# Turning y and x1 by DMA transposes instead of on TensorE, with the W_out product one chunk later

## The chip, the cores and the metric

The kernel runs on one core of a Trainium2 chip. The metric is device time in microseconds (us) of one execution. The profile is of one execution on the same kind of chip; its times are us from the start of the span unless marked ns.

## What is computed

The input u has 4 sequences of 1024 tokens with 512 features. The reference is one layer of a state-space mixer and one feed-forward layer, each followed by a residual sum and a layer norm.

```python
zxbcdt = u @ W_in.T                                  # z 1024, xBC 1280, dt 16 columns
xBC = silu(conv4(xBC) + conv_b)                      # x 1024, B 128, C 128
dt = softplus(dt + dt_bias)
y_diag = einsum(M, xc)                               # M = (C B^T) * L * dt inside a chunk
y_off  = einsum(C, prev, exp(dA_cs))                 # from the state carried by a scan
y  = y_diag + y_off + Dp * xc
yg = y * silu(z)
yg = yg * rsqrt(mean(yg * yg) + EPS)
x  = layernorm(u + (yg * norm_w) @ W_out.T)          # x1 in the kernel
out = layernorm(x + ffn(x))                          # ternary W_up, W_gate, W_down, hidden 2048
```

## The kernel before, in words

The 4096 tokens are cut into 8 tiles (t = 0 to 7) of 512 tokens, and each tile into 4 chunks (c = 0 to 3) of 128; k = 4 t + c counts the chunks. Two tiles make a sequence. Operands that need more than 16 bits are split into a high and a low half in float16, and a product is then the sum of three (W_in, W_out) or two (feed-forward) products.

A tile has two phases. In the first, the mixer steps (`mix`, 13 of them) project ten blocks of channels (`xp`, L558), convolve them, turn them to tokens (`tr`, L611) and work out dt and the decays; between them stand the up, gate and down products of the tile before (`up`, L736; `down`, L745). In the second, the loop over chunks goes through state products (`y_state`, `new_state`), the product with the masked decays (`y_chunk`, L692), the gate z of the next chunk (`gate`, L558), its decays (`decay`, L660, exponentials L1310, mask L1026), and the last down products of the tile before (`ffn_last`).

What the change touches is the way from y to x1T. y of a chunk (128 tokens x 1024, float32) is gated (L1064), squared and summed on ScalarE (`rms`, L1319, the square itself is thrown away), its inverse root is made on GpSimd (L1460, L1461), ScalarE scales y in place (`rms_scale`, L1325), TensorE turns it in eight 128 x 128 blocks into two banks (`turn_y`, L704), ScalarE writes the high half of yT (L1333) and VectorE the low half (L1074). 24 products with W_out (`project`, L715) follow; VectorE adds the residual `res` (L1088), statistics follow (L1079, L1080, L1467 to L1469), ScalarE normalises x1 (`x1_norm`, L1339), TensorE turns it in four blocks (`turn_x1`, L726), and ScalarE (L1347) and VectorE (L1100) write the halves of x1T, which the up products of the tile read.

The order on each engine comes from a plan. `phase2` and the lists around it make one list of steps (PLAN); each step's due time is the sum of LENGTH of the steps before it (in us, TensorE work only); each engine sorts its own steps by that time plus a lag by name (LAG, and LAG0 for the start). So a step's place differs from engine to engine, and every engine works its list in order and waits on semaphores. SP (SyncE) issues all transfers, in order too: loads of uT, of the residual (L1548), small copies for the decays (L1541) and stores (L1552). PSUM has two rings of four banks: psM and psF. `keep_warm` (L551) issues products whose result nobody reads, with counts from WARM.

yT has one buffer, which lies over the mixer's cs buffers; zs2 (silu of z) has two slots, by parity of the chunk; x1T has one buffer.

## Time and profile before

| | us |
|---|---|
| median of 3 runs | 1745.38 |
| lowest and highest | 1744.13, 1745.70 |
| the profiled execution's own time | 1743.44 |
| span of its profile | 1742.2 |
| busy TensorE, VectorE, ScalarE, GpSimd | 1616.6, 1169.2, 734.3, 339.2 |
| mean granted TensorE clock | 0.971 |

The span runs from the first to the last instruction of the profiled execution. Busy time is the time in which an engine had at least one instruction; the ends of matmuls are modelled, so neighbours overlap a little, and the time that one costs the stream is read from one start to the next. A row of a group ends with the idle time of the engine before its instructions and what ended it. Tile by tile the pattern repeats about every 200 us from tile 1 on.

### The profile page before, as it was taken

The page shows a single profiled execution, that of the slowest core. Times are in us where ns is not written, and L with a number is a line of the kernel's source. Part 1 is how long each engine was busy: PE and PEld are TensorE (multiplying, and loading weights), DVE is VectorE, ACT ScalarE, POOL GpSimd, SP SyncE. Part 2 cuts the span into 40 slices and gives each one's busy share as a digit, 9 for nine tenths or more (in the row PEclk, how much of TensorE's full clock was granted, in tenths as well). Part 3 has the DMA queues.
Part 4 walks back from the last instruction along what each step waited for, and adds up shares of the span by engine and source line. Part 5 has one row for each costly group of instructions (what it writes and reads, how often), then busy time and mean ns, then how long its engine had stood idle before and what let it go on. Part 6 is the DMA issues. An engine that isn't in the chain of part 4 may idle for free.

```text
span 1742.2 us, 22244 instructions
## 1 busy us (share of the span) xinstructions
PE 1616.6 (93%) x8370; PEld 860.4 (49%) x8370; DVE 1169.2 (67%) x2051; ACT 734.3 (42%) x1159; POOL 339.2 (19%) x415
## 2 busy tenths in 40 slices
PE   5658899999999999999999999999999999999898
PEld 3445545555444554455444555455544554455443
DVE  6755757766856677577766768676775668656444
ACT  5765644335433454334533345334533345333322
POOL 1003400242001410143001420033100340024200
PEclk9769999999999999999999999999999999989899
DMA  7132100000000000001000000000000000000000
GB/s 255 38 121 79 55 1 1 20 25 31 1 14 18 19 25 1 14 19 43 1 14 7 25 31 1 14 19 19 25 1 13 25 13 1 14 1 25 13 0 24
DMA packets 26634, 46.47 MB, mean 27 GB/s; under 512 B 8608, under 2 KB 9120, under 8 KB 25504
## 3 DMA queue, kind: packets, MB, share of 16 engines
q1 hardware_dynamic: 26528, 45.06, 7.7%
q8 instruction: 66, 1.08, 0.3%
q14 instruction: 40, 0.33, 0.1%
HBM read 36.26 MB, written 8.39 MB: 26 GB/s over the span
## 4 chain that ended last, share of the span: by engine, by line
PE 67%; DVE 11%; ACT 7%; POOL 4%; issue 4%; DVEq 0%; ACTq 0%; POOLq 0%
PE psF L736 24%; PE psM L558 15%; PE psF L745 10%; PE psM L715 5%; PE psM L692 3%; PE psF L715 3%; POOL S L1445 2%; PE psM L611 1%; PE psM L704 1%; DVE st L1079 1%; DVE work L1026 1%; PE psF L660 1%; DVE x L1088 1%; ACT work L1251 1%; ACT work L1319 1%
## 5 line engine op out<-in xcount | busy, mean ns | idle before, releaser
L736 PE MATMUL psF<-x1T,Wup 128*128 128x512 f16 x1024 | 243.5, 381 | 3.9 <-DVE work L1108 2.5
L736 PE MATMUL psF<-x1T,Wgate 128*128 128x512 f16 x1024 | 241.9, 379 | 0.0
L558 PE MATMUL psM<-uTs,Win 128*128 128x512 f16 x960 | 222.8, 385 | 8.2 <-DVE Win L848 7.3
L745 PE MATMUL psF<-Wdown,hid 128*128 128x512 fp8e4 x1024 | 228.7, 379 | 0.4 <-DVE hid L1118 0.4
L558 PE MATMUL psM<-Win,uTs 128*128 128x512 f16 (+1 forms) x1152 | 198.9, 322 | 1.5 <-issue 1.4
L1118 DVE TENSOR_TENSOR hid<-work,hid 128x512 f16<-128x512 f32 x128 | 97.7, 764 | 143.4 <-ACT hid L1355 143.4
L957 DVE SCALAR_TENSOR_TENSOR work<-work,cw 128x512 f32<-128x512 f32 x240 | 179.8, 749 | 5.7
L1364 ACT ACTIVATE work<-psF,wsc 128x512 f32<-128x512 f32 x128 | 88.0, 688 | 222.5 <-PE psF L736 211.9
L1428 POOL TENSOR_TENSOR work<-xtok,dts 128x1024 f32<-128x1024 f32 x28 | 53.3, 1903 | 575.5 <-ACT xtok L1270 575.5
L736 PEld LDWEIGHTS psF<-x1T,Wgate 128*128 128x128 fp8e4 x1024 | 100.3, 98 | 121.0 <-issue 0.4
L736 PEld LDWEIGHTS psF<-x1T,Wup 128*128 128x128 fp8e4 x1024 | 99.9, 98 | 120.5 <-DVE work L1108 5.4
L745 PEld LDWEIGHTS psF<-Wdown,hid 128*128 128x128 f16 x1024 | 100.0, 98 | 120.1 <-issue 3.4
L558 PEld LDWEIGHTS psM<-uTs,Win 128*128 128x128 f16 x960 | 94.0, 99 | 121.1 <-issue 18.2
L1007 DVE SCALAR_TENSOR_TENSOR work<-work,psM 128x512 f32<-128x512 f32 x64 | 44.0, 687 | 148.5 <-ACT work L1299 148.5
L692 PEld LDWEIGHTS psM<-work 128*128 128x128 f32 x1024 | 126.9, 200 | 22.9 <-issue 19.2
L692 PE MATMUL psM<-work 128*128 128x64 f32 x1024 | 127.1, 281 | 10.7 <-DVE work L1026 6.3
L558 PEld LDWEIGHTS psM<-Win,uTs 128*128 128x128 f16 x1152 | 89.0, 101 | 89.8 <-issue 17.3
L715 PE MATMUL psM<-Wout,work 128*128 128x512 f16 x576 | 128.2, 379 | 0.0
L1355 ACT ACTIVATE hid<-work 128x512 f16<-128x512 f32 x128 | 79.9, 625 | 67.5 <-DVE work L1114 66.2
L1445 POOL TENSOR_TENSOR S<-S,dec 128x1024 f32<-128x1024 f32 x24 | 48.4, 2015 | 269.3 <-PE psM L671 168.2
L1108 DVE SCALAR_TENSOR_TENSOR work<-work,psF 128x512 f32<-128x512 f32 x128 | 87.1, 680 | 16.6 <-ACT work L1364 16.6
L1339 ACT ACTIVATE x<-x,st 128x512 f32<-128x512 f32 x32 | 26.0, 812 | 169.5 <-POOL st L1469 169.5
(208 smaller groups left out, 2270.4 us busy)
## 6 DMA issues: line engine op xcount, KB each, us to landing
uTf<-in_uT SPq DMA_DIRECT2D x8, 1024.0 KB, 5.5
res<-in_u SPq DMA_DIRECT2D x32, 256.0 KB, 2.7
out_y<-x SPq DMA_DIRECT2D x32, 256.0 KB, 2.0
hid<-in_W_inT SPq DMA_DIRECT2D x4, 512.0 KB, 8.4
work<-in_W_inT SPq DMA_DIRECT2D x1, 2048.0 KB, 9.5
hid<-in_W_upT SPq DMA_DIRECT2D x2, 1024.0 KB, 6.4
hid<-in_W_gateT SPq DMA_DIRECT2D x2, 1024.0 KB, 5.5
hid<-in_W_downT SPq DMA_DIRECT2D x2, 1024.0 KB, 5.4
```

The source lines that it names most:

```text
L558: i = mm(bank, w if channels_out else x, x if channels_out else w, start=(kd == 0 and wi == ui), stop=(kd == KD - 1 and wi == 1))
L692: i = mm(bank[:, (h - w * HW) * HD:(h - w * HW + 1) * HD], Lm[:, h, :], xdt[:, h * HD:(h + 1) * HD], start=True, stop=True)
L715: i = mm(bank[:, :], yT[:, yi * XT + x, :], Wout[:, wi, x, :], start=(x == 0 and yi == wi), stop=(x == XT - 1 and yi == 1))
L736: ins = mm(bank[:, :], Wm[:, kd, e * P:(e + 1) * P], x1T[:, i, kd, :], start=(kd == 0 and i == 0), stop=(kd == KD - 1 and i == 1))
L745: ins = mm(bank[:, :], hid[:, i, n, c * P:(c + 1) * P], Wdown[:, h * EH + n, :], start=(n == 0 and i == 0), stop=(n == EH - 1 and i == 1))
L957: ins = v.scalar_tensor_tensor(acc[:, r, :], pre[:, s, 1 + tap:1 + tap + T], cw[:, ct, tap:tap + 1], acc[:, r, :], ALU.mult, ALU.add)
L1108: v.scalar_tensor_tensor(fp[:, b, :], fth[:, b, :], 1.0, Ub[:, :], ALU.add, ALU.mult).then_inc(sem["ff_p"], 1)
L1118: v.tensor_tensor(hid[:, 1, e % EH, :], fh[:, b, :], hid[:, 0, e % EH, :], ALU.subtract).then_inc(sem["hid_lo"], 1)
L1355: act(hid[:, 0, e % EH, :], fh[:, e % 2, :], ACT.Copy).then_inc(sem["hid_hi"], 1)
L1364: act(fth[:, e % 2, :], bank_of["up", t, e][:, :], ACT.Tanh, scale=UP_T).then_inc(sem["ff_tanh"], 1)
L1428: g.tensor_tensor(heads(xs, H), heads(xtok[:, c, :], H), dts[:, 8, ch].unsqueeze(2).broadcast_to([P, H, HD]), ALU.mult).then_inc(sem["xs_d ...
L1445: g.tensor_tensor(heads(S[:, :], H), heads(S[:, :], H), dec[:, 2, c * H:(c + 1) * H].unsqueeze(2).broadcast_to([P, H, HD]), ALU.mult).then ...
```

## The change

y is normalised straight into float16 halves on the token side: ScalarE writes the high half (the factor 1024 now sits in the root), VectorE the low half, both into the slot of zs2 that the chunk's gate has just been read from (`y16`). One DMA transpose, issued by SP, turns both halves (128 x 2048) into yT. x1 is split in the same way into a new tile `x16` (128 x 1024) and turned by one DMA transpose into x1T. TensorE's transposes and their banks go. In the plan, the product with W_out of chunk c - 1 stands behind y of chunk c, x1 is normalised and turned later, and that of the last chunk stands between steps of the next tile. LAG, LAG0 and WARM have new numbers.

```diff
+        x16 = sb("x16", [P, 2, D], F16)
...
+        y16 = zs2[:, :, :].rearrange("p s n -> p (s n)").bitcast(F16).rearrange("p (s i n) -> p s i n", s=2, i=2)
...
-                if c:
-                    plan.append(("x1_norm", t, c - 1))
                 if ahead and c < 3:
                     plan.append(("u_scale", t + 1, c))
-                if last:
-                    spare(early)
-                plan.append(("y_chunk", t, c, 0))
+                plan += [("y_chunk", t, c, 0), ("y_chunk", t, c, 1), ("rms", t, c), ("rms_scale", t, c), ("turn_y", t, c)]
                 if c:
-                    plan.append(("turn_x1", t, c - 1))
-                plan += [("y_chunk", t, c, 1), ("rms", t, c), ("rms_scale", t, c)]
+                    plan.append(("project", t, c - 1))
+                    if c + 1 < NC:
+                        plan.append(("res", t, c + 1))
                 spare(filler, 2 if c >= NC - 2 else 1)
                 if last:
-                    spare(early, 2)
+                    spare(early, 3)
                 else:
                     plan += [("cb", t, c + 1), ("gate", t, c + 1, 0)]
                 if done is not None and f < NC:
                     plan.append(("ffn_last", done, f))
-                plan.append(("turn_y", t, c))
...
+                if c:
+                    plan += [("x1_norm", t, c - 1), ("turn_x1", t, c - 1)]
                 spare(filler)
                 if ahead and c == NC - 2:
                     plan.append(("u_split", t + 1))
-                plan.append(("project", t, c))
                 spare(filler)
-                if c + 2 < NC:
-                    plan.append(("res", t, c + 2))
-            spare(early)
-            plan.append(("x1_norm", t, NC - 1))
-            spare(early)
-            plan.append(("turn_x1", t, NC - 1))
+            plan.append(("project", t, NC - 1))
+            spare(early, 2)
+            plan += [("x1_norm", t, NC - 1), ("turn_x1", t, NC - 1)]
             return plan + filler
...
+            "PE": dict(cb=1.1, cs=0.4, dec=-5.2, decay=-1.8, down=1.1, dt_first=-2.6, ffn_last=-1.4,
+                gate=-1.3, new_state=0.4, project=-1.3, tr=-2.1, turn_x1=6.5, turn_y=-0.1, u_scale=-1.3, up=0.2,
+                y_chunk=-4.1, y_state=-2.8),
...
+            "SP": dict(ffn_store=-4.2, load_uT=-19.5, res=-1.0, turn_x1=1.1, turn_y=-3.3),
...
-        WARM = {'wsum': 12, 'tr': 0, 'y_state': 1, 'new_state': 0, 'y_chunk': 0, 'turn_y': 0, 'turn_x1': 2}
+        WARM = {'wsum': 1, 'tr': 9, 'y_state': 0, 'new_state': 0, 'y_chunk': 0, 'turn_y': 0, 'turn_x1': 3}
...
             def project_out(t, c):
                 k = NC * t + c
                 pe.wait_ge(sem["wout_lo"], XT)
+                pe.wait_ge(sem["yT_in"], 16 * (k + 1))
...
             def up(t, e):
                 pe.wait_ge(sem["ffn_ready"], 1)
-                pe.wait_ge(sem["x1T_lo"], NC * (t + 1))
+                pe.wait_ge(sem["x1T_in"], 16 * NC * (t + 1))
...
             def turn_y(t, c):
                 k = NC * t + c
-                for w in range(2):
...
+                hi, lo = (y16[:, c % 2, i, :] for i in range(2))
+                ve.wait_ge(sem["y_hi"], k + 1)
+                v.scalar_tensor_tensor(lo, y, st[:, t % 2, c, 1:2], hi, ALU.mult, ALU.subtract).then_inc(sem["y_lo"], 1)
...
             def turn_x1(t, c):
                 k = NC * t + c
...
+                ve.wait_ge(sem["x1_hi"], k + 1)
+                v.scalar_tensor_tensor(x16[:, 1, :], x1[:, c, :], NORM_GAIN, x16[:, 0, :], ALU.mult,
+                                       ALU.subtract).then_inc(sem["x1_lo"], 1)
...
-                se.wait_ge(sem["y_gate"], 2 * (k - 2) + 2)
+                se.wait_ge(sem["yT_in"], 16 * (k - 1))
...
             def rms_scale(t, c):
                 k = NC * t + c
                 se.wait_ge(sem["rms_r"], k + 1)
-                act(y, y, ACT.Copy, scale=st[:, t % 2, c, 1:2]).then_inc(sem["y_norm"], 1)
...
+                se.wait_ge(sem["y_ss"], k + 1)
+                act(y16[:, c % 2, 0, :], y, ACT.Copy, scale=st[:, t % 2, c, 1:2]).then_inc(sem["y_hi"], 1)
...
+                se.wait_ge(sem["x1_norm"], k + 1)
+                se.wait_ge(sem["x1T_in"], 16 * k)
+                act(x16[:, 0, :], x1[:, c, :], ACT.Copy, scale=NORM_GAIN).then_inc(sem["x1_hi"], 1)
...
+            def turn_y(t, c):
+                k = NC * t + c
+                sy.wait_ge(sem["y_lo"], k + 1)
+                sy.wait_ge(sem["po_full"], k)
+                if c == 0:
+                    sy.wait_ge(sem["cs_done"], 2 * t + 2)
+                nc.sync.dma_start_transpose(yT[:, :, :], y16[:, c % 2, :, :].rearrange("p i n -> p (i n)")).then_inc(
+                    sem["yT_in"], 16)
+
+            def turn_x1(t, c):
+                k = NC * t + c
+                sy.wait_ge(sem["x1_lo"], k + 1)
+                sy.wait_ge(sem["gate_full"], ET * t)
+                sy.wait_ge(sem["wout_lo"], XT)
+                nc.sync.dma_start_transpose(
+                    x1T[:, :, :, c * P:(c + 1) * P].rearrange("p i k n -> p (i k) n"),
+                    x16[:, :, :].rearrange("p i n -> p (i n)")).then_inc(sem["x1T_in"], 16)
```

## Rows read from the trace of the kernel before

**Rows 1.** The page's head: span, and busy time of each engine.

```profile
span 1742.2 us, 22244 instructions
PE 1616.6 (93%) x8370; PEld 860.4 (49%) x8370; DVE 1169.2 (67%) x2051; ACT 734.3 (42%) x1159; POOL 339.2 (19%) x415
```

**Rows 2.** Busy us by stretch: length, PE, PEld, DVE, ACT, POOL, granted clock, DMA.

```profile
75.00:100.00 25.00, 10.69 (x51) 10.16 (x52) 10.02 (x18) 15.54 (x24) 3.76 (x2) 0.61 0.23 76
...
772.80:796.90 24.10, 23.33 (x123) 13.39 (x123) 16.29 (x27) 8.71 (x14) 10.95 (x14) 1.00 0.08 22
900.00:925.00 25.00, 25.00 (x121) 11.84 (x120) 12.85 (x18) 7.30 (x12) 3.76 (x2) 1.00 0.08 23
1625.00:1650.00 25.00, 17.13 (x90) 9.79 (x88) 10.00 (x17) 6.88 (x10) 6.36 (x13) 0.87 0.03 11
```

**Rows 3.** TensorE groups by form: busy us, mean ns, idle before and releaser.

```profile
L704 PE MATMUL psM<-ident,work 128*128 128x128 f32 x192 | 26.1, 281 | 16.7 <-ACT work L1325 16.7
...
L726 PE MATMUL psM<-ident,x 128*128 128x128 f32 x96 | 15.3, 282 | 10.0 <-ACT x L1339 10.0
...
L704 PE MATMUL psF<-ident,work 128*128 128x128 f32 x64 | 9.6, 298 | 12.8 <-ACT work L1325 12.8
...
L726 PE MATMUL psF<-ident,x 128*128 128x128 f32 x32 | 5.4, 295 | 5.0 <-ACT x L1339 5.0
```

**Rows 4.** TensorE's timeline over one chunk of tile 3: start, length, work.

```profile
772.76 0.66 PE L726 MATMUL psM<-ident,x 128*128 128x128 f32 x4 [0.54 <-ACT x L1339]
773.25 1.90 PE L692 MATMUL psM<-work 128*128 128x64 f32 x16
...
781.03 1.04 PE L704 MATMUL psM<-ident,work 128*128 128x128 f32 x8
781.90 0.39 PE L644 MATMUL psM<-CTt,BT 128*128 128x128 f32 x2
...
785.58 5.34 PE L715 MATMUL psM<-Wout,work 128*128 128x512 f16 x24
790.76 1.88 PE L671 MATMUL psM<-S,CTt 128*128 128x512 f32 x4
...
796.86 0.66 PE L726 MATMUL psM<-ident,x 128*128 128x128 f32 x4 [0.77 <-ACT x L1339]
```

**Rows 5.** TensorE's timeline around the last chunk of tile 7.

```profile
1628.51 1.90 PE L692 MATMUL psM<-work 128*128 128x64 f32 x16
...
1635.43 1.09 PE L704 MATMUL psF<-ident,work 128*128 128x128 f32 x8 [1.57 <-ACT work L1325]
1637.60 6.65 PE L715 MATMUL psF<-Wout,work 128*128 128x512 f16 x24 [1.07 <-DVE work L1074]
1648.28 1.11 PE L726 MATMUL psF<-ident,x 128*128 128x128 f32 x4 [4.03 <-ACT x L1339]
1650.81 1.46 PE L736 MATMUL psF<-x1T,Wup 128*128 128x512 f16 x3 [1.42 <-DVE x1T L1100]
```

**Rows 6.** TensorE's timeline in tile 0, second phase.

```profile
136.09 2.84 PE L551 MATMUL psM<-ident,ones 128*128 128x128 f32 x24
...
166.14 1.94 PE L704 MATMUL psM<-ident,work 128*128 128x128 f32 x8 [4.57 <-ACT work L1325]
...
216.76 1.94 PE L704 MATMUL psF<-ident,work 128*128 128x128 f32 x8 [5.80 <-ACT work L1325]
```

**Rows 7.** ScalarE and VectorE by form: splits of float32 in SBUF into float16 halves.

```profile
L1164 ACT ACTIVATE uTs<-uTf,sc 128x1024 f16<-128x1024 f32 x16 | 17.6, 1163 | 0.0
...
L819 DVE SCALAR_TENSOR_TENSOR uTs<-uTf,sc,uTs 128x1024 f16<-128x1024 f32 x16 | 19.8, 1279 | 0.0
```

**Rows 8.** DMA issues: size of one, median us from issue to landing.

```profile
res<-in_u SPq DMA_DIRECT2D x32, 256.0 KB, 2.7
...
hid<-in_W_downT SPq DMA_DIRECT2D x2, 1024.0 KB, 5.4
...
heads_to<-cs_to SPq DMA_DIRECT2D x96, 4.0 KB, 1.7
```

More of the change, by code:

```diff
@@ L386, in build @@
         LENGTH = dict(xp=2.6, tr=0.5, dt_first=0.9, cs=0.9, dec=0.2, up=3.45, down=3.45, ffn_last=3.45, gate=2.6, cb=0.2, decay=1.75,
-                      y_state=1.75, new_state=1.75, y_chunk=1.75, turn_y=0.9, project=5.2, turn_x1=0.45)
+                      y_state=1.75, new_state=1.75, y_chunk=1.75, project=5.2)
         LAG = {
-            "ALL": dict(cb=5.1, decay=0.1, dt_first=-0.1, new_state=0.2, turn_y=-0.4, xs=3.2, y_state=1.0),
-            "PE": dict(cb=1.4, dec=-0.4, decay=-2.3, down=0.1, dt_first=0.6, gate=0.1, new_state=-0.3,
-                tr=-2.2, turn_y=0.5, u_scale=-2.7, up=0.1, y_state=-1.6),
@@ L392, in build @@
-            "DVE": dict(cb=1.8, dec=0.4, decay=-0.6, dt_first=0.5, dt_second=5.3, new_state=2.1,
-                project=1.9, scale_z=-7.0, turn_x1=-0.1, turn_y=0.9, u_scale=-2.5, xdt=-0.9, y_chunk=1.1,
-                y_state=-2.1),
-            "ACT": dict(conv=3.3, decay=-0.6, ffn_store=2.1, gate=1.4, rms=-1.4, tr=-1.0, turn_y=0.2,
-                u_split=-0.4, up=-0.2, x1_norm=-0.8, xp=0.7),
-            "POOL": dict(ffn_last=1.9, new_state=-1.2, project=6.5, rms=-1.0, xs=-9.2),
-            "SP": dict(res=-2.8, turn_x1=2.0, turn_y=2.0),
+            "ALL": dict(cb=4.5, decay=-1.1, down=0.5, dt_first=-0.6, dt_second=1.4, ffn_last=1.1,
+                ffn_store=0.6, gate=1.7, load_uT=23.6, new_state=-2.8, res=-2.6, rms_scale=0.1, scale_z=-10.3,
+                silu=-0.3, tr=4.3, turn_x1=0.5, u_scale=0.3, u_split=1.2, xdt=-0.2),
@@ new lines, in build @@
+            "PE": dict(cb=1.1, cs=0.4, dec=-5.2, decay=-1.8, down=1.1, dt_first=-2.6, ffn_last=-1.4,
+                gate=-1.3, new_state=0.4, project=-1.3, tr=-2.1, turn_x1=6.5, turn_y=-0.1, u_scale=-1.3, up=0.2,
+                y_chunk=-4.1, y_state=-2.8),
+            "DVE": dict(cb=0.4, cs=1.5, cs_split=5.8, dec=1.3, decay=-0.5, dt_first=1.6, dt_second=6.5,
+                project=4.5, scale_z=-4.5, silu=0.4, turn_y=2.0, u_scale=1.9, u_split=0.9, up=2.6, xdt=-1.7,
+                y_chunk=-3.2, y_state=-2.1),
@@ L409, in build @@
-            "SP": dict(ffn_store=1.9, res=-15.0, turn_x1=2.9),
+            "ALL": dict(cb=0.2, dt_first=2.4, dt_second=0.2, ffw1_abs=0.8, ffw2_abs=-1.6, ffw2_round=-0.1,
+                gate=2.5, inz=-0.5, new_state=5.7, project_1=1.3, scale_z=0.2, u_scale=0.7, xs=-0.7),
+            "PE": dict(cb=0.2, dec=-0.3, decay=-1.0, dt_first=-7.7, ffw0_round=-0.5, ffw2_abs=14.1,
+                ffw2_round=2.2, inx=16.3, new_state=-0.8, outw=0.1, tr=-0.4, y_chunk=0.4, y_state=-3.1),
+            "DVE": dict(conv=-1.6, decay=-2.1, dt_second=-1.1, ffw1_abs=-4.1, ffw2_abs=4.6, ffw2_round=-0.1,
+                inx=1.4, inz=0.2, new_state=-2.1, scale_z=1.3, u_scale=1.8, u_split=-0.1, xdt=-2.3,
+                y_chunk=-1.0, y_state=-1.9),
@@ L433, in key @@
                 lag, what = LAG0 if start else LAG, name(*step)
+                if start and len(step) > 2:
+                    time += LAG0["ALL"].get(f"{what}_{step[2]}", 0.0) + LAG0[engine].get(f"{what}_{step[2]}", 0.0)
                 return time + lag["ALL"].get(what, 0.0) + lag[engine].get(what, 0.0)
@@ L517, in build @@
                 hold(psM, "yc", k, a[2])
-            elif what == "turn_y":
-                hold(psF if last else psM, "yt", k, 0)
-                hold(psF if last else psM, "yt", k, 1)
             elif what == "project":
                 hold(psF if last else psM, "po", k)
-            elif what == "turn_x1":
-                hold(psF if last else psM, "xt", k)
             elif what == "up":
@@ L694, in y_chunk @@
                 i.then_inc(sem["yc_full"], 1)
-            def turn_y(t, c):
-                k = NC * t + c
-                if t == 0:
-                    keep_warm(WARM["turn_y"], "yt", k, 0)
-                for w in range(2):
-                    pe.wait_ge(sem["y_norm"], k + 1)
-                    bank = take("yt", k, w)
-                    for x in range(XB):
-                        i = nc.tensor.transpose(bank[:, x * P:(x + 1) * P],
-                                                y[:, (XB * w + x) * P:(XB * w + x + 1) * P], ident[:, :])
-                    i.then_inc(sem["yt_full"], 1)
             def project_out(t, c):
@@ L1324, in rms_scale @@
                 se.wait_ge(sem["rms_r"], k + 1)
-                act(y, y, ACT.Copy, scale=st[:, t % 2, c, 1:2]).then_inc(sem["y_norm"], 1)
-            def turn_y(t, c):
-                k = NC * t + c
-                for w in range(2):
-                    hi = yT[:, XB * w:XB * w + XB, :].rearrange("p x n -> p (x n)")
-                    se.wait_ge(sem["yt_full"], 2 * k + w + 1)
-                    se.wait_ge(sem["y_ss"], k + 1)
-                    act(hi, bank_of["yt", k, w][:, :], ACT.Copy, scale=NORM_GAIN).then_inc(sem["yT_hi"], 1)
+                se.wait_ge(sem["y_ss"], k + 1)
+                act(y16[:, c % 2, 0, :], y, ACT.Copy, scale=st[:, t % 2, c, 1:2]).then_inc(sem["y_hi"], 1)
             def x1_norm(t, c):
```

70 lines of the change are left out of this document (20 added, 50 removed).

## The prediction

> **What bounds the kernel now.** I read the page's head first: TensorE is busy 1616.6 of 1742.2 us, so its stream of work all but sets the time and no other engine is near it [rows 1]. Then the busy times by stretch. In a stretch of up and gate products (900 to 925 us) TensorE has no gap. In one chunk of the second phase (772.8 to 796.9 us) it is busy 23.33 of 24.10 us while VectorE has 16.29, GpSimd 10.95 and ScalarE 8.71. Only at the start (75 to 100 us) and around the last chunk (1625 to 1650 us) does it stand for longer [rows 2]. So the change is worth what it takes from TensorE's stream and from TensorE's waits, less the new waits it brings.
>
> Third, TensorE's groups by form: the transposes of y (256, over both rings of banks) and of x1 (128), and before each the idle time that ScalarE's normalising ends: 16.7 + 12.8 + 10.0 + 5.0 = 44.5 us [rows 3]. The busy time there counts overlapping ends; what the stream pays is read from starts that follow each other. In a chunk the y transposes take 781.90 - 781.03 = 0.87 us, those of x1 0.49 us, and the chunk of 24.10 us has 0.77 us of idle at its x1 [rows 4].
>
> **Transposes off TensorE.** 32 chunks x (0.87 + 0.49) = 43.5 us.
>
> **Waits at the transposes.** Of the 44.5 us, 1.57 + 4.03 = 5.6 lie at the last chunk [rows 5] and are replaced, not removed (below); 4.57 + 5.80 = 10.4 lie in tile 0 [rows 6], where I count half, since what fed y there is late whoever turns it: 5.2. The other 28.5 us go: the product with W_out no longer follows its own y but the next chunk's. From the new plan and lags the stream of a chunk is: y of chunk c, product of c-1 (5.18 us, 785.58 to 790.76 [rows 4]), gate half, down product, decay, gate half, state products, y of c+1, product of c. With the transposes and the wait gone a chunk is 24.10 - 0.87 - 0.49 - 0.77 = 22.0 us. Together -33.7 us.
>
> **What is late next in a chunk.** y of a chunk ends on TensorE; the normalised y is there 5.02 us later (1628.51 + 1.90 to 1635.43 [rows 5], chain of gate, square, root, scale). The scale now writes the high half itself, and VectorE's one pass for the low half takes what the same form takes elsewhere, 1.28 us [rows 7]: the turn is issued about 6.3 us behind y, when the product before it (5.18 us) has freed yT. The product needs it 22.0 us behind y: 15.7 us are there for a turn. On SP, turn_y comes before the next store and the turn of x1; the load of the next residual is wanted only a chunk later. Passes on ScalarE and VectorE fall by two and one per chunk; those engines have room, so I count nothing (VectorE's one pass is twice as wide). Two added waits fall on work that is already done: the gate's tanh of chunk c+1 waits for the turn of c-1, which the W_out product just ahead of that gate needed too, and x1's high half waits for the x1 turn one chunk back, 22 us earlier. If turns took longer than that, both would hold ScalarE and the exponentials behind them.
>
> **What one turn costs.** No transposing transfer is in the trace. Nearest by size: 256 KB in 2.7 us, 1024 KB in 5.4 us, so 512 KB of y about 3.6 us on a straight line, 256 KB of x1 2.7 us: the low ends. High ends: each 128 x 128 block as its own small transfer inside SBUF, one behind another, at the 1.7 us of the 4 KB copy: 16 x 1.7 = 27.2 and 8 x 1.7 = 13.6 us [rows 8]. I take 5.5 and 4 us, half again over the rows of equal bytes, because those are the same queue and amount, while nothing says that blocks wait for each other. By these, y's turn is hidden in every chunk but the last. The Trainium skill, "VectorE: DVE Perf Modes", section "The three transpose paths", speaks against the change: it gives 1309 ns for a 128 x 128 16-bit block through the DMA crossbar against 390 ns on TensorE, and advises TensorE where PSUM can take the result. No run here shows the first figure; on TensorE the float32 blocks here cost 0.87 / 8 = 0.11 us in a row [rows 4]. As an estimate, blocks in series at that page's figure would make 20.9 us for y and 10.5 us for x1, which is the slow rival below with a smaller price.
>
> **Into the next tile.** The first up product needs x1 of the last chunk. By the planner's lengths 2.6 + 3.1 + 4.0 + 3.1 = 12.8 us of projection, transposes and dt work stand between the last W_out product and it. ScalarE's normalising is listed 5.7 us behind that product; with it, the halves (half of 1.16 and of 1.28 us [rows 7]) and about 1 us of queueing the turn is issued at 8.7 us. 8.7 + 4 = 12.7, just covered; I allow 2 us over seven tiles. Each us more on the x1 turn costs 7 us: this is the tightest place.
>
> **The last chunk of tile 7.** Nothing covers it but the product before (5.18) and the down product (3.45 by the planner): 8.6 us. y is turned 6.3 + 5.5 = 11.8 us behind its product: 3.2 us idle. After the last W_out product x1 takes 4.03 us (1644.25 to 1648.28 [rows 5]), the halves 1.2, the turn 4: 9.2 us idle. 12.4 us replace 1.57 + 1.07 + 4.03 + 1.42 = 8.1 us [rows 5]: +4.3 us.
>
> **Warm-up products.** Before a weight sum, 12 become 1: the two groups of 2.84 us inside tile 0's chunks (136.09 is one [rows 6]) lose 2.6 us each; the four pairs before x1's transposes and the three single ones before the state product go too, 11 x 2.84 / 12 = 2.6 us: -7.8 us. Nine are added before each of tile 0's nine transposes of the mixer: 81 x 2.84 / 12 = 19 us at the price of [rows 6]. I cost them at nothing: TensorE stands 14.3 of 25 us in 75 to 100 us [rows 2], in a start that waits for weights. Uncovered they cost up to 19 us. The re-ordered start I take as 0, with 8 us either way.
>
> **The sum.** 1742.2 - 43.5 - 33.7 + 2 + 4.3 - 7.8 = 1663.5 us span. The profiled execution took 1743.44, 1.2 us over its span, and the median 1745.38 stands 1.9 above it: 1666.6, said as 1667 us.
>
> **Rivals.** *The turns take longer but fit a chunk* (12 and 9 us, 21 together, under 22.0). Then up waits 8.7 + 9 - 12.8 = 4.9 us in seven tiles (34 instead of 2), and the last chunk's idle grows by 6.5 + 5: 1667 + 32 + 11.5 = 1711 us. For it: no row shows a transposing transfer; against: 2.7 us for the same bytes. 0.17.
>
> *The transfer queue becomes the bound* (slower). If the blocks go one behind another, a chunk's turns take 27.2 + 13.6 = 40.8 us where TensorE needs 22.0. Three gaps per tile of 18.8 us, and some 19 us at the tile's end (21.7 + 9.6 over my turns, 12 of it covered): 75 us x 8 = 600, about 2270 us. Break-even is where 78 / 8 = 9.8 us per tile are lost, at about 24.5 us for both turns: three gaps of 2.5 us, and the rest at up. For it: the 4 KB copy, tiny as it is, takes 1.7 us; against: those 1.7 us hold for single transfers, and larger ones are far faster per byte [rows 8]. 0.11. (With the skill's figure, an estimate of 31.4 us per chunk, three gaps of 9.4 and some 10 us at the end would give about 1970 us; no run here bears on it yet.)
>
> *Another chain holds the chunk at 24.1 us*, exp, mask and y on ScalarE and VectorE: 32 x 2.1 = 67 us come back, 1734 us. Against it: VectorE is busy 16.29 of 24.10 [rows 2]. 0.04.
>
> **How the numbers follow.** My forecast, 0.68, spans on its own 1646 (turns at the low ends, all of tile 0's idle gone, the start 8 us better) to 1690 (warm-up products uncovered). The range goes on to 1710 and so takes in most of the first rival: 0.81. What a measurement can tell from no change is about 0.2%, 3.5 us. Faster: 0.68 + 0.17 + 0.02 of the third; same 0.02; slower 0.11 with the rest: 0.87, 0.02, 0.11.
>
> **What would show it.** Right: a chunk near 22.0 us; no wait of TensorE on yT in tiles 1 to 6; under 2 us per tile on x1T at the first up product; turns landing in 4 to 7 us; two waits of about 3 and 9 us after the last y. Wrong: turns above 10 us (up waits in each tile), W_out products that wait for yT in every chunk, TensorE gaps before y (masks late), or a start past 125 us that is longer than now.

## The result and the profile after

The changed kernel takes 1700.25 us in the median (1698.94 to 1700.41), the kernel before beside it 1745.32: ratio 0.9741, 95% interval 0.9724 to 0.9758, so 45 us less where 78 were forecast. The profiled execution's span is 1699.2 us, 43.0 less than before. The head of the page of the changed kernel, as [rows 1] of before:

```profile
span 1699.2 us, 21494 instructions
PE 1573.6 (93%) x7994; PEld 814.3 (48%) x7994; DVE 1185.9 (70%) x2019; ACT 703.3 (41%) x1095; POOL 392.9 (23%) x415
```

TensorE is busy 1616.6 - 1573.6 = 43.0 us less, and the span is 43.0 us shorter. So TensorE's idle time is what it was: 1742.2 - 1616.6 = 125.6 us before, 1699.2 - 1573.6 = 125.6 us after. All of the gain is work taken off TensorE; the 44.5 us of waits ahead of the transposes [rows 3] are gone and as much has come back elsewhere. The groups of TensorE by form in the changed kernel (busy us, mean ns, idle before and releasers) show where:

```profile
L709 PE MATMUL psF<-x1T,Wup 128*128 128x512 f16 x1024 | 243.7, 381 | 14.3 <-DMA x1T<-x 8.5 <-issue 3.3 <-DVE work L1076 2.5
...
L553 PE MATMUL psM<-Win,uTs 128*128 128x512 f16 x768 | 182.7, 389 | 10.4 <-ACT xtok L1238 10.4
...
L698 PE MATMUL psF<-Wout,work 128*128 128x512 f16 x192 | 46.1, 400 | 6.7 <-DMA work<-work 6.7
L655 PE MATMUL psF<-heads_to,cs_from 128*128 128x512 f16 x128 | 39.5, 390 | 22.9 <-DVE x L1102 13.6 <-DVE work L1076 7.0 <-DVE work L1082 2.3
```

The largest new one stands ahead of the decay products (L655, L660 before, where no idle time stood): they wait for banks of psF that VectorE has not emptied, behind the down products (L1102, their add) and the up and gate products (L1076, L1082). The timeline of TensorE in tile 4 of the changed kernel, in two places, one where the wait stands and one with the last two W_out products:

```profile
942.40 0.81 PE L655 MATMUL psF<-heads_to,cs_from 128*128 128x512 f16 x3
945.42 0.39 PE L655 MATMUL psF<-heads_to,cs_from 128*128 128x512 f16 x1 [2.22 <-DVE x L1102]
...
979.16 5.34 PE L698 MATMUL psM<-Wout,work 128*128 128x512 f16 x24
...
1001.16 5.34 PE L698 MATMUL psM<-Wout,work 128*128 128x512 f16 x24
...
1016.70 5.34 PE L698 MATMUL psF<-Wout,work 128*128 128x512 f16 x24
```

1001.16 - 979.16 = 22.0 us: a chunk without that wait takes what was forecast, against 24.10 before [rows 4], and no W_out product of tiles 1 to 6 waits for its turn. VectorE's timeline at the wait shows its order, y's low half (L1044) ahead of the add (L1102):

```profile
941.77 0.67 DVE L980 SCALAR_TENSOR_TENSOR work<-work,psM 128x512 f32<-128x512 f32 x1
942.37 2.34 DVE L1044 SCALAR_TENSOR_TENSOR work<-work,st 128x1024 f16<-128x1024 f32 x1
944.63 0.74 DVE L1102 SCALAR_TENSOR_TENSOR x<-psF,wsc,x 128x512 f32<-128x512 f32 x1
```

The DMA issues of the changed kernel give the turns, the unknown of the forecast: 4.3 us for y (512 KB) and 3.0 us for x1 (256 KB), against 5.5 and 4 taken; a load of the residual takes 3.2 instead of 2.7 us [rows 8].

```profile
res<-in_u SPq DMA_DIRECT2D x32, 256.0 KB, 3.2
...
work<-work SPq DMA_TRANSPOSE x32, 4.3
x1T<-x SPq DMA_TRANSPOSE x32, 3.0
```

Around the last chunk of the last tile the timeline of TensorE answers to [rows 5]:

```profile
1576.16 3.68 PE L687 MATMUL psM<-work 128*128 128x64 f32 x32
...
1590.85 7.04 PE L698 MATMUL psF<-Wout,work 128*128 128x512 f16 x24 [2.38 <-DMA work<-work]
1606.37 3.59 PE L709 MATMUL psF<-x1T,Wup 128*128 128x512 f16 x8 [8.48 <-DMA x1T<-x]
```

To see where along the run the gain is missing, mark the first decay-scan product (L637 before, L632 after) of tiles 0, 1 and 7. First the kernel before, then the changed one (timeline of TensorE):

```profile
71.25 0.33 PE L637 MATMUL psM<-dts,tri_le 128*128 128x64 f32 x2
...
295.64 0.33 PE L637 MATMUL psM<-dts,tri_le 128*128 128x64 f32 x2
...
1487.98 0.33 PE L637 MATMUL psM<-dts,tri_le 128*128 128x64 f32 x2
```

```profile
76.14 0.33 PE L632 MATMUL psM<-dts,tri_le 128*128 128x64 f32 x2
...
298.62 0.43 PE L632 MATMUL psM<-dts,tri_le 128*128 128x64 f32 x2 [0.38 <-DVE res L914]
...
1449.99 0.33 PE L632 MATMUL psM<-dts,tri_le 128*128 128x64 f32 x2
```

| stretch | before | after | difference | forecast |
|---|---|---|---|---|
| start | 71.3 | 76.1 | +4.9 | 0 |
| tile 0 | 224.4 | 222.5 | -1.9 | -18.4 |
| tiles 1 to 6 | 1192.3 | 1151.4 | -41.0 | -55.3 |
| from there to the end | 254.2 | 249.2 | -5.0 | -4.9 |

The forecast column shares out the sum of the prediction: in every tile 43.5 / 8 for the transposes and, from tile 1 on, 28.5 / 7 of waits less 2 / 7 at up; in tile 0 also 5.2 and 7.8, at the end 4.3 back. Two places are open: 14 us in tiles 1 to 6, and 21 us in the start and tile 0.

### The profile page after: what moved, and what is told of

The parts are those of the page before. It is cut to its first block, busy times and chain, and to the rows that moved or that the text cites. A ratio compares the mean times of both kernels' runs of the same rounds, so it can differ in the third digit from the quotient of the medians.

```text
span 1699.2 us, 21494 instructions
## 1 busy us (share of the span) xinstructions
PE 1573.6 (93%) x7994; PEld 814.3 (48%) x7994; DVE 1185.9 (70%) x2019; ACT 703.3 (41%) x1095; POOL 392.9 (23%) x415
## 2 busy tenths in 40 slices
DMA packets 126983, 71.59 MB, mean 42 GB/s; under 512 B 108960, under 2 KB 109472, under 8 KB 125856
## 4 chain that ended last, share of the span: by engine, by line
PE 73%; DVE 13%; ACT 4%; issue 4%; DMA 1%; POOL 0%; DVEq 0%; ACTq 0%; POOLq 0%; SPq 0%
PE psF L709 23%; PE psM L553 15%; PE psF L718 10%; PE psM L698 7%; PE psM L687 6%; PE psF L698 3%; PE psM L677 2%; PE psM L666 2%; PE psM L606 1%; DVE work L1076 1%; PE psF L655 1%; ACT hid L1313 1%; DVE work L1082 1%; DVE work L930 1%; DVE work L1044 1%
## 5 line engine op out<-in xcount | busy, mean ns | idle before, releaser
L709 PE MATMUL psF<-x1T,Wup 128*128 128x512 f16 x1024 | 243.7, 381 | 14.3 <-DMA x1T<-x 8.5
L553 PE MATMUL psM<-Win,uTs 128*128 128x512 f16 (+1 forms) x1152 | 193.5, 316 | 10.4 <-ACT xtok L1238 10.4
L698 PE MATMUL psM<-Wout,work 128*128 128x512 f16 x576 | 131.7, 386 | 4.9 <-DVE work L1032 3.5
L1425 POOL TENSOR_SCALAR st<-st 128x1 f32<-128x1 f32 x64 | 35.6, 557 | 417.7 <-DVE st L1049 417.3
L1286 ACT ACTIVATE work<-work 128x1024 f16<-128x1024 f32 x32 | 33.8, 1056 | 186.1 <-DVE work L1037 186.1
L1102 DVE SCALAR_TENSOR_TENSOR x<-psF,wsc,x 128x512 f32<-128x512 f32 x64 | 47.9, 749 | 83.1 <-PE psF L718 83.1
L1214 ACT ACTIVATE work<-psM,sc 128x512 f32<-128x512 f32 x80 | 54.9, 686 | 117.2 <-PE psM L553 110.2
```

Source lines behind the costliest of these rows:

```text
L553: i = mm(bank, w if channels_out else x, x if channels_out else w, start=(kd == 0 and wi == ui), stop=(kd == KD - 1 and wi == 1))
L698: i = mm(bank[:, :], yT[:, yi * XT + x, :], Wout[:, wi, x, :], start=(x == 0 and yi == wi), stop=(x == XT - 1 and yi == 1))
L709: ins = mm(bank[:, :], Wm[:, kd, e * P:(e + 1) * P], x1T[:, i, kd, :], start=(kd == 0 and i == 0), stop=(kd == KD - 1 and i == 1))
L1102: v.scalar_tensor_tensor(x1[:, c, :], bank_of["dn", t, h, c][:, :], FS, x1[:, c, :], ALU.mult, ALU.add).then_inc(sem["ff_sum"], 1)
L1214: act(pre[:, n % 2, 1 + HALO:1 + HALO + T], bank[:, :], ACT.Copy, scale=comb).then_inc(sem["xp_out"], 1)
```

## The experiments

Each ran beside the kernel before on the same chip (the median of the kernel before was 1743.9 to 1745.3 us there). "Changed" is the kernel of the change.

**1. Without the warm-ups of the start.** The prediction cost 81 warm-up products ahead of the mixer's transposes at nothing.

```diff
-        WARM = {'wsum': 1, 'tr': 9, 'y_state': 0, 'new_state': 0, 'y_chunk': 0, 'turn_y': 0, 'turn_x1': 3}
+        WARM = {'wsum': 1, 'tr': 0, 'y_state': 0, 'new_state': 0, 'y_chunk': 0, 'turn_y': 0, 'turn_x1': 3}
```

> The changed kernel without the nine warm-up products ahead of each of tile 0's nine transposes of the mixer (81 fewer products whose result nobody reads). Theory (they stand in TensorE's way: the mixer of tile 0 ends 4.9 us later than before, 76.14 instead of 71.25 us): 1693 to 1698 us against 1700. Rival (their place is idle anyway, and they keep TensorE's clock up): 1700 or more, with a lower granted clock in the first 76 us.

1698.83 us, ratio 0.9741 (0.9724 to 0.9757): in the median no clear difference from the changed kernel, and just above the theory's range. Its executions took 1695.99, 1696.36, 1701.3 and 1701.45 us, and the profile is of the first of these. In it the first scan product comes at 71.47 us, 4.7 earlier, tile 0 takes 224.5 instead of 222.5, and the idle time ahead of those transposes (L606) grows from 6.1 to 11.3 us; its span of 1694.7 us is 4.5 below the changed kernel's. So the later start is mostly the warm-ups. What they cost in all lies between nothing and those 4.5 us; where two executions lose the time again, no trace shows.

**2. The decay behind the gate half.** To give VectorE time to empty the banks:

```diff
-            "PE": dict(cb=1.1, cs=0.4, dec=-5.2, decay=-1.8, down=1.1, dt_first=-2.6, ffn_last=-1.4,
+            "PE": dict(cb=1.1, cs=0.4, dec=-5.2, decay=-0.9, down=1.1, dt_first=-2.6, ffn_last=-1.4,
```

> The changed kernel with one number of the plan changed: TensorE's lag of the decay product from -1.8 to -0.9 us, which puts it behind the second half of the gate instead of ahead of it. Theory (3.5 us per tile are lost because the decay product follows at once on the up and down products whose banks of psF VectorE has not emptied): the wait ahead of the decay products goes from 3.5 to under 0.5 us per tile, the total to 1675 to 1682 us. Rival (the masks then come later, and y waits for them instead): the idle time moves to the y products and the total stays within 4 us of 1700.

1784.46 us, ratio 1.0235 (1.0219 to 1.0252): slower than before the change. TensorE's groups of this run:

```profile
L677 PE MATMUL psM<-work,Btok 128*128 128x512 f32 x112 | 67.8, 702 | 53.5 <-DVE work L980 53.5
...
L655 PE MATMUL psF<-heads_to,cs_from 128*128 128x512 f16 x128 | 33.2, 382 | 0.0
```

The decay's wait is gone, as the theory said, and 53.5 us of a new one stand ahead of the state product: its psM bank holds the gate's second half, which VectorE reads (L980) only after the masks, and the masks wait for the later decay. Both expectations of the time fell. The decay's place was a trade; to win anything, the wait has to be taken away at VectorE (run 7).

**3. The order alone.** The changed kernel's plan and lags with the turns on TensorE, as before (the square's discarded output gets a place of its own):

```diff
-                if c:
-                    plan.append(("x1_norm", t, c - 1))
...
+                    plan.append(("project", t, c - 1))
...
-                act(yT[:, 0:XT, :].rearrange("p x n -> p (x n)"), y, ACT.Square,
+                act(spill[:, :], y, ACT.Square,
```

> The changed plan and lags (W_out product one chunk later) with both turns back on TensorE, y's behind the down product, x1's where the plan has it, and a place of its own for the square nobody reads. Theory (of the gain, the 43.5 us of transposes belong to the DMA, the waits in front of them to the order): 1700 + 40 to 48 = 1740 to 1748 us with chunks of 23.4 us and little idle time in front of the transposes. Rival (the new order gives the gain, the place of the transposes is secondary): 1715 us or less.

1751.15 us, ratio 1.0041 (1.0027 to 1.0055). TensorE's groups of this run, the y turns (L706) and the x1 turns (L728):

```profile
L706 PE MATMUL psM<-ident,work 128*128 128x128 f32 x192 | 25.1, 273 | 1.0 <-DVE CBm L1002 0.7 <-ACT work L1326 0.4
L728 PE MATMUL psM<-ident,x 128*128 128x128 f32 x96 | 15.5, 287 | 14.6 <-ACT x L1340 14.6
...
L728 PE MATMUL psF<-ident,x 128*128 128x128 f32 x32 | 6.1, 322 | 24.9 <-ACT x L1340 24.9
```

This is 3 us above the theory's range and far from the rival's. The waits ahead of y's turns go (29.5 to 1.0 us), those ahead of x1's grow (15.0 to 39.5): the order alone moves the waits and gains nothing. The lags are those of the changed kernel; lags fitted to turns on TensorE were not tried.

**4. Only x1 by transfer.** The kernel before, y still turned on TensorE ahead of its own W_out product:

```diff
+            def turn_x1(t, c):
+                k = NC * t + c
+                sy.wait_ge(sem["x1_lo"], k + 1)
...
+                nc.sync.dma_start_transpose(
+                    x1T[:, :, :, c * P:(c + 1) * P].rearrange("p i k n -> p (i k) n"),
+                    x16[:, :, :].rearrange("p i n -> p (i n)")).then_inc(sem["x1T_in"], 16)
```

> Edit: the kernel before with x1 alone split on the token side and turned by a transfer; y is still turned on TensorE and its project product stands where it stood, the order is otherwise that of before. Theory (what leaves TensorE is what counts, and the waits ahead of x1's transposes go with it): 32 x 0.49 = 15.7 us of products and 10 to 15 us of waits go, up waits for the last x1 turn by a few us a tile: 1712 to 1726 us. Rival (the gain of the change hangs on y, whose project now stands behind the next chunk's y; x1's transposes were only in the gap that ended on VectorE or ScalarE): 1736 to 1748 us, with waits ahead of up on x1T or ahead of decay on psF's banks in place of the transposes.

1737.91 us, ratio 0.9957 (0.994 to 0.9973), the rival's figure. The y transposes of this run (L702; [rows 3] of before):

```profile
L702 PE MATMUL psM<-ident,work 128*128 128x128 f32 x192 | 27.8, 291 | 21.4 <-ACT work L1312 20.8
...
L702 PE MATMUL psF<-ident,work 128*128 128x128 f32 x64 | 9.6, 298 | 16.6 <-ACT work L1312 16.6
```

Their wait grew from 29.5 to 38.0 us: while a W_out product follows its own y, time saved at x1 is in part spent waiting for ScalarE's scale of y, and 14.2 instead of 3.9 us stand ahead of the up products. So neither the order alone nor x1's transfer alone is worth much (+0.4% and -0.4%); the whole change is worth 2.6%. y's transfer in the old order was not run.

**5. Every turn twice.** Each turn is issued twice, the second when the first has landed (the form without that wait has no time):

```diff
-                nc.sync.dma_start_transpose(yT[:, :, :], y16[:, c % 2, :, :].rearrange("p i n -> p (i n)")).then_inc(
-                    sem["yT_in"], 16)
+                for n in (2 * k, 2 * k + 1):
+                    sy.wait_ge(sem["yT_in"], 16 * n)
+                    nc.sync.dma_start_transpose(yT[:, :, :], y16[:, c % 2, :, :].rearrange("p i n -> p (i n)")).then_inc(
+                        sem["yT_in"], 16)
...
```

> Edit: every turn is sent twice, the second after SyncE has seen the first land, so that every turn takes about double (about 8.6 us for y, 6 us for x1) while every other engine's order stays as in the changed kernel. Theory (in a steady tile the turns lie beside other work; the 45 us and not 78 have another cause): the chunks inside a tile stay at 22.0 us; what shows is the last chunk of the last tile, where y's turn stands bare (+4.3 there and +3 for x1's), tile 0, and up's first product in the tiles where x1's turn landed only 0.9 us ahead (about +2 in each of six): 1710 to 1726 us. Rival (the turns set the pace of a chunk, as the prediction's first rival had it): every chunk grows by some us, chunks at 23 us or more, 1735 us or more.

1750.62 us, ratio 1.0032 (1.0019 to 1.0044). Inside a tile the theory holds: W_out products at 988.27 and 1010.27, 22.0 us apart. But the time is far above its bound, in the rival's range, though the rival's longer chunk is not there. TensorE's timeline of this run at the end of tile 0 and of tile 4:

```profile
229.32 6.99 PE L698 MATMUL psF<-Wout,work 128*128 128x512 f16 x24 [10.23 <-DMA work<-work]
...
1048.53 5.35 PE L698 MATMUL psF<-Wout,work 128*128 128x512 f16 x24 [0.56 <-DMA work<-work]
...
1069.76 3.60 PE L709 MATMUL psF<-x1T,Wup 128*128 128x512 f16 x8 [2.15 <-DMA x1T<-x]
```

and a window behind the last of these waits (columns as in [rows 2]):

```profile
1069.00:1074.00 5.00, 4.24 (x11) 1.49 (x12) 2.95 (x6) 1.87 (x4) 0.00 (x0) 0.50 0.73 213
```

The turns have slack in mid-tile and next to none at the tile's ends, where the last W_out product and up come soon behind them; tile 0 takes 234.4, a steady tile 198 to 204 instead of 194 to 196. Each wait also costs more than its own length: the eight up products behind the 2.15 us took 3.60 us, against 1.9 where no wait stands. The granted clock there is 0.50 of the full 2.4 GHz, which is the lower of TensorE's two levels, 1.2 GHz. With turns of twice the length the change is worth nothing.

**6. The start's order as before**, and its warm-up counts:

```diff
         LAG0 = {
-            "ALL": dict(cb=0.2, dt_first=2.4, dt_second=0.2, ffw1_abs=0.8, ffw2_abs=-1.6, ffw2_round=-0.1,
-                gate=2.5, inz=-0.5, new_state=5.7, project_1=1.3, scale_z=0.2, u_scale=0.7, xs=-0.7),
...
+            "ALL": dict(dt_first=-0.3, ffw2_abs=1.0, new_state=0.9, turn_x1=0.3, u_split=-2.7),
...
-        WARM = {'wsum': 1, 'tr': 9, 'y_state': 0, 'new_state': 0, 'y_chunk': 0, 'turn_y': 0, 'turn_x1': 3}
+        WARM = {'wsum': 12, 'tr': 0, 'y_state': 0, 'new_state': 0, 'y_chunk': 0, 'turn_y': 0, 'turn_x1': 3}
```

> Edit: the changed kernel with the start's order (lags of the weights' loading and of the first steps) and the warm-ups as they stood in the kernel before; the steady part is untouched. Theory (the change's new order of the start and of tile 0 gave back 10 to 20 us: the start is 4.9 us longer and tile 0 gained 1.6 instead of 18): 1682 to 1692 us, with the first dec product back at about 71 us and tile 0 at 205 to 215 us. Rival (tile 0 is held by work that neither order shortens, and the old order does not fit the new steps): 1698 us or more.

1719.88 us, ratio 0.9859 (0.9844 to 0.9873): 20 us slower than the changed kernel, in the rival's range (1698 us or more). The start is back at 71.4 us, but tile 0 takes 243.8; TensorE waits there for GpSimd (10.9 us) and for weight sums (9.0 us) ahead of the state products. The old lags were set for other steps, so this run says only that the old order of the start fits the new turns worse, not what holds tile 0.

**7. The add ahead of y's split.** On VectorE, L1102 of the first chunk and its statistics ahead of L1044; no other order changes. It is so in seven tiles (the expectation says six), but in the seventh the decay waited for L1102 only 0.36 us:

```diff
-                project=4.5, scale_z=-4.5, silu=0.4, turn_y=2.0, u_scale=1.9, u_split=0.9, up=2.6, xdt=-1.7,
+                project=4.5, scale_z=-4.5, silu=0.4, turn_y=4.0, u_scale=1.9, u_split=0.9, up=2.6, xdt=-1.7,
```

> Edit: in six tiles VectorE takes down's add of the first chunk ahead of y's low half of that chunk, so that the psF bank on which the fourth decay product waits comes free 2.2 us earlier; nothing else moves. Theory (the decay's wait on that bank is one of the terms that took the gain, and nothing else lies just behind it): the 13.6 us of wait on the add go, 1686 to 1690 us. Rival (a step gains nothing because the engines meet again at the next wait, as when the decay was moved behind the gate half): the 2.2 us come back as idle time ahead of another product, of the gate's second half or of new_state, 1696 to 1701 us.

1691.57 us (1687.37 to 1693.51), ratio 0.9693 (0.9678 to 0.9709): 8 to 9 us less than the changed kernel, between the two expectations, nearer the theory's. TensorE's groups, then its first scan products of tiles 1 and 7, of this run:

```profile
L677 PE MATMUL psM<-work,Btok 128*128 128x512 f32 x112 | 61.0, 654 | 6.9 <-DVE work L980 6.9
...
L655 PE MATMUL psF<-heads_to,cs_from 128*128 128x512 f16 x128 | 38.5, 382 | 9.3 <-DVE work L1076 6.9 <-DVE work L1082 2.3
```

```profile
298.63 0.43 PE L632 MATMUL psM<-dts,tri_le 128*128 128x64 f32 x2 [0.38 <-DVE res L914]
...
1438.39 0.33 PE L632 MATMUL psM<-dts,tri_le 128*128 128x64 f32 x2
```

The 13.6 us on the add are gone and 6.2 us (6.9 less the 0.7 of the changed kernel) come back ahead of the state product. Tiles 1 to 6 take 1438.39 - 298.63 = 1139.8 us, as in the profiles of runs 8 to 12, which keep this edit; that is 52.6 less than before: of the 14 us missing there, 11.6 were this one place in VectorE's order.

Less idle time makes only 13.6 - 6.2 = 7.4 of these 11.6 us. Most of the rest is TensorE's clock behind the wait. In the changed kernel the gate products behind the decay take 4.2 to 4.4 us in three of the six tiles and 2.75 in the other three; one of each, from its timeline, and the windows around them (columns as in [rows 2]):

```profile
751.83 4.44 PE L553 MATMUL psM<-Win,uTs 128*128 128x512 f16 x12
...
1143.14 2.75 PE L553 MATMUL psM<-Win,uTs 128*128 128x512 f16 x12
```

```profile
751.00:758.00 7.00, 6.39 (x18) 2.74 (x19) 6.12 (x11) 1.98 (x3) 3.43 (x3) 0.76 0.40 75
1142.00:1149.00 7.00, 6.08 (x21) 2.83 (x22) 6.93 (x13) 2.10 (x3) 4.73 (x4) 1.00 0.40 75
```

In run 7 they take 2.75 us in all six, at a granted clock of 1.00. The three tiles gain 2.7 to 2.8 us each, the other three 1.1.

**8 to 10. Other engines' order in tile 0**, on top of 7. In 8 VectorE splits the next tile's u behind the last chunk's y instead of ahead of it:

```diff
-                inx=1.4, inz=0.2, new_state=-2.1, scale_z=1.3, u_scale=1.8, u_split=-0.1, xdt=-2.3,
+                inx=1.4, inz=0.2, new_state=-2.1, scale_z=1.3, u_scale=1.8, u_split=7.5, xdt=-2.3,
```

> Edit, on top of the kernel with down's add ahead of y's split: in tile 0 alone VectorE takes the low half of the next tile's u (4.1 us beside GpSimd) behind the last chunk's y adds and y split instead of ahead of them. Theory (tile 0 gained little because VectorE and ScalarE, which still make the weights there, hold y's adds and so the turns; TensorE's transposes were not what it waited for): the project product's wait on y's add (3.5 us) goes and tile 0's last turn lands about 4 us earlier, tile 0 at 218 to 221 us, 1684 to 1688 us in all. Rival (the next tile's first products wait for that half, so the time comes back as a wait ahead of them): tile 0 stays at 223 to 225 us, 1690 to 1694 us.

1691.24 us, ratio 0.9693 (0.968 to 0.9706). In 9 ScalarE takes the last eviction (L1238) and the first chunk's z and exponentials ahead of weights:

```diff
-            "ACT": dict(conv=0.1, decay=-0.7, dt_first=-2.5, ffw1_abs=0.2, tr=0.6, u_split=-3.2, xp=2.0),
+            "ACT": dict(conv=0.1, decay=-0.7, dt_first=-2.5, ffw1_abs=0.2, tr=0.6, tr_9=-0.5, gate_0=-2.0, decay_0=-4.0, u_split=-3.2, xp=2.0),
```

> Edit, on top of the same kernel: on ScalarE, in tile 0 alone, the last eviction of x's transposes comes ahead of two rounds of weights instead of behind them (the gate product waits 10.4 us for it), and z's first half and the four exponentials of chunk 0 come ahead of two of Wgate's passes (4.2 us). Theory (ScalarE's order in tile 0 holds the first chunk's y): the wait of 10.4 us goes, the first y product starts 3 to 5 us earlier and tile 0 is 3 to 8 us shorter, 1683 to 1689 us. Rival (ScalarE's work on the weights is the same in sum, and the weight sums on which TensorE waits next come as late or later): the wait moves to the spread products and y products, 1690 to 1695 us.

1691.05 us, ratio 0.9694 (0.968 to 0.9707). In 10 both stand together, without the warm-ups of run 1 (81 products; the 108 of the expectation is a slip):

> Edit: the two edits of tile 0 together with down's add ahead of y's split, and without the 108 warm-up products ahead of the start's transposes. Theory (tile 0 is held by the other engines' order, and each of these steps is on the path): 1674 to 1684 us, with the first dec product at about 71 us and tile 0 at 214 to 222 us. Rival (each wait taken away comes back as another, as with the decay behind the gate half): 1688 us or more.

1689.64 us, ratio 0.968 (0.9666 to 0.9693). No run differs from 7 by more than its interval, and tile 0 takes 226.7, 227.1 and 228.2 us: all three theories fell. (The profile of run 7, with 224.0 us, is of its execution of 1687.37 us, 4 us under its median, so a few us between these tiles say nothing.) In 9 the wait of 10.4 us is gone and this stands in its place (TensorE's timeline of run 9):

```profile
116.58 3.65 PE L687 MATMUL psM<-work 128*128 128x64 f32 x16 [6.49 <-DVE work L999]
```

**11 and 12. The clock in tile 0.** The windows of TensorE's granted clock (columns as in [rows 2]) in the second phase of tile 0, first of the kernel before, then of the changed one:

```profile
142.00:160.00 18.00, 17.25 (x95) 10.69 (x93) 15.15 (x26) 7.63 (x9) 6.28 (x6) 1.00 0.36 107
160.00:182.00 22.00, 17.43 (x78) 9.29 (x75) 13.81 (x23) 16.13 (x20) 7.64 (x7) 0.92 0.34 106
```

```profile
142.00:160.00 18.00, 16.43 (x75) 9.92 (x76) 13.99 (x21) 8.19 (x6) 4.99 (x5) 0.81 0.56 187
160.00:182.00 22.00, 19.77 (x77) 11.81 (x76) 13.99 (x21) 16.41 (x20) 10.33 (x10) 0.77 0.32 87
```

Before, the transposes and warm-ups stood in the waits there; now nothing does, and the mean clock falls from 1.00 and 0.92 of the full 2.4 GHz to 0.81 and 0.77, a mixture with the lower level of 1.2 GHz (0.63 and 0.77 in run 7). Run 11 fills the waits with products that nobody reads:

```diff
-        WARM = {'wsum': 1, 'tr': 9, 'y_state': 0, 'new_state': 0, 'y_chunk': 0, 'turn_y': 0, 'turn_x1': 3}
+        WARM = {'wsum': 1, 'tr': 9, 'y_state': 0, 'new_state': 0, 'y_chunk': 16, 'turn_y': 0, 'turn_x1': 3}
...
+                if t == 0:
+                    keep_warm(36 if c == NC - 1 else 16, "po", k)
```

> Edit, on top of the kernel with down's add ahead of y's split: in tile 0 alone, warm-up products (they compute nothing that is used) fill the places where the transposes no longer stand: 16 ahead of each chunk's y products, 16 ahead of each project product and 36 ahead of the last, 148 in all. Theory (in tile 0 the transposes and warm-ups of the kernel before filled the waits and held TensorE's granted clock up; without them it falls in the waits, and the products behind a wait take up to twice as long, which is what took tile 0's gain): the granted clock between 100 and 240 us comes back to 0.9 or more, the last project product to about 5.4 us from 7.6 and the y products to about 3.7 from 6 to 7; tile 0 is 6 to 15 us shorter, 1677 to 1686 us in all. Rival (the other engines pace tile 0 whatever TensorE's clock, as the three runs before showed for single waits): tile 0 stays within 3 us of 224, 1688 to 1695 us. Second rival (the warm-ups stand in the way): 1696 us or more.

1701.57 us, ratio 0.9764 (0.9744 to 0.9784): the second rival, with tile 0 at 238.2 us. Run 12 fits their number to the waits:

```diff
+                    keep_warm((3, 0, 7, 20)[c], "po", k)
...
-                    keep_warm(WARM["y_chunk"], "yc", k, 0)
+                    keep_warm((0, 7, 8, 13)[c], "yc", k, 0)
```

> Edit, on top of the kernel with down's add ahead of y's split: in tile 0 alone, warm-up products sized to the waits that stand there: 7, 8 and 13 ahead of the y products of chunks 1 to 3, 3, 7 and 20 ahead of the project products of chunks 0, 2 and 3; at 0.24 us each they take 13.7 us, against waits of about 14.5 us in those places (148 of them, which took about 36 us, held the clock at 0.9 to 1.0 and cost 14 us of tile 0 all the same). Theory (the fallen clock behind the waits took tile 0's gain): the products behind the waits run at 3.7 us (y) and 5.4 us (project) and tile 0 is 4 to 10 us shorter than 224, 1681 to 1688 us in all. Rival (the other engines' chain paces tile 0, and TensorE's slower products behind its waits are mostly hidden in the next wait): tile 0 stays within 3 us of 224, 1689 to 1695 us.

1690.86 us, ratio 0.969 (0.9677 to 0.9704): as run 7, and the rival's range. Windows, then TensorE's timeline, of run 12:

```profile
142.00:160.00 18.00, 15.12 (x93) 10.02 (x92) 13.37 (x19) 8.20 (x6) 4.32 (x5) 1.00 0.54 184
160.00:182.00 22.00, 19.38 (x104) 11.52 (x102) 13.98 (x21) 16.41 (x20) 10.69 (x10) 1.00 0.33 89
```

```profile
210.65 3.36 PE L546 MATMUL psM<-ident,ones 128*128 128x128 f32 x14 [6.11 <-DVE work L1034]
213.79 6.33 PE L700 MATMUL psM<-Wout,work 128*128 128x512 f16 x24
```

The clock is back at 1.00 in both windows, tile 0 takes 224.09 us (224.04 in run 7), and the medians differ by 0.7 us. The faster products only wait longer for VectorE, as at the 6.11 us. So the fallen clock is real and costs next to nothing in tile 0, where other engines set the pace; in tiles 1 to 6, where TensorE does, it cost some 4 us (run 7).

## Why the prediction was right and wrong

**Right: the sign, the range and the four prices that could be read.** "32 chunks x (0.87 + 0.49) = 43.5 us" came out as 43.0 of busy time. That it agrees to half a us is in part luck: the 43.0 is net of all else on TensorE, such as state products (58.8 instead of 53.0 us) and decay products (39.5 instead of 32.8) that grew and warm-ups that shrank. A chunk of 22.0 us came out as 22.0. The turns landed in 4.3 and 3.0 us, inside the bounds and near the rows of equal bytes by which the value was chosen: the slow rival was rightly held to be unlikely. Here 16 blocks of y take 4.3 us together, 0.27 us each. The Trainium skill, "VectorE: DVE Perf Modes", section "The three transpose paths", gives 1309 ns for one block on this path; multiplied by the blocks of one large transfer, as the prediction's estimate of 20.9 us had it, it does not hold, and the measurement decides. "Just covered" for up fits too: in tiles 1 to 6 no wait on x1T stands, and the +2 us were not needed there.

**Right: the last chunk.** Between the last y (1576.16 + 3.68 = 1579.84) and up (1606.37) lie 26.5 us; the waits of 2.38 and 8.48 us answer to the 3.2 and 9.2 forecast, and the end is 5.0 us shorter, forecast 4.9.

**Wrong: "The other 28.5 us go."** The waits ahead of the transposes went, but the stream was written down from the new plan without asking who frees the banks that each step takes. The decay products (L655) stand right behind up, gate and down products in the same ring psF, and VectorE empties them later: 22.9 us of new wait. Run 7 shows the main one, 2.2 us a tile, to be the order of two VectorE instructions: with them swapped, tiles 1 to 6 lose 52.6 us of the 55.3 forecast. VectorE's pass for y's low half, priced at 1.28 us, took 2.34 in just these places (see the last section), and the sum had no term for a clock that falls behind a wait. That VectorE is busy only 16 of 24 us in a chunk was the reason to count nothing for it, and it was no reason: the add was late by its place in the list.

**Wrong: tile 0 and the start, 21 of the missing us.** The forecast took 5.4 us of transposes, 5.2 of waits and 7.8 of warm-ups off tile 0 as though TensorE's stream set its time, and the start's re-ordering as 0. Tile 0 gave 1.9 and the start took 4.9. The 81 warm-ups were held to be covered because TensorE stands idle for 14.3 us between 75 and 100 us; in the changed kernel six of their nine groups come before 76 us, between 39 and 75. And the turns themselves are not covered in tile 0, as this line of the changed kernel's timeline of TensorE shows:

```profile
223.02 7.04 PE L698 MATMUL psF<-Wout,work 128*128 128x512 f16 x24 [4.36 <-DMA work<-work]
```

With the same order and the turns on TensorE (run 3) tile 0 took 312.75 - 76.02 = 236.7 us, so off TensorE they do save 14.2 us there; but the new order, with these lags, cost 12.3 of them (236.7 against 224.4), and with the old one (run 6) the new turns fit worse still, 243.8. Runs 8 to 10 and 12 show that neither the single waits on VectorE and ScalarE that they took away nor TensorE's clock set tile 0's length: it stays at 224 to 228 us in all of them. That something other than TensorE paces it is what these runs leave; which chain of VectorE, ScalarE, turns and weight loads does, no run singled out, and it stays open.

**The rivals.** "Another chain holds the chunk at 24.1" was the one that held in part, not by exponentials or masks but by banks in psF. The first rival (longer turns) would have cost more than its 1711 us: run 5, with about 8.6 and 6 us, took 1750.6, since behind a wait at a tile's end the clock was lower too (0.50) and the products took longer.

**What beats both.** Run 10 (1689.64 us, 0.968) and run 7 (1691.57, 0.9693) are faster than the changed kernel (0.9741) and not separated from each other; run 7 is one number in a list of lags.

## What to carry to other kernels

Work taken off the engine that bounds came back one for one here; waits in front of it did not, and will not until you know what each later step waits for in the new order. For every step that moves up behind another, name the buffer it takes, who empties that buffer, and where the emptying stands in that engine's own list: a place in a list, not the busy share, decides. A stretch in which the bounding engine already has gaps (here tile 0) should be priced by the other engines' work, and a saving there counted as nothing until a run shows it. A wait of about 2 us on the bounding engine can cost more than itself: behind it the clock fell in three of six tiles here.
